# Projections of a transformer layer by seven block products, with attention moved beside the feed-forward

**Trace summary.** The page is one execution under the profiler, slowest core; times in us unless marked ns, Lnnn a source line. Parts: engine busy times, 40 slices in busy tenths (PEclk is TensorE's granted clock), DMA queues, the critical chain, the costliest instruction groups (busy, mean ns, idle before and its releaser), DMA issues.

```text
span 6342.4 us, 79289 instructions; the slowest of 8 cores (6332.1 to 6342.4 us)
## 1 busy us (share of the span) xinstructions
PE 6271.0 (99%) x30656; PEld 2974.2 (47%) x30656; DVE 2015.6 (32%) x4244; ACT 942.8 (15%) x1336; POOL 314.4 (5%) x598
## 2 busy tenths in 40 slices
PE   6999999999999999999999999999999999999999
PEld 3444444444444444444445454545454444444444
DVE  4322332232244444100143434343441333332000
ACT  3111111111111111000022222222221111110000
POOL 0000000000000000000000000000000000000000
PEclk9999999999999999999999999999999999999999
DMA  8555555555466566777666656565756444445554
GB/s 195 106 109 103 107 104 109 105 103 109 88 114 120 103 114 125 143 135 141 118 113 108 115 108 117 106 119 105 111 110 118 97 77 80 80 78 108 136 135 116
DMA packets 572636, 711.57 MB, mean 112 GB/s; under 512 B 422256, under 2 KB 455152, under 8 KB 522352
## 3 DMA queue, kind: packets, MB, share of 16 engines
q0 software_dynamic: 85536, 437.29, 40.2%
q1 hardware_dynamic: 486736, 269.21, 18.7%
HBM read 975.87 MB, written 67.11 MB: 164 GB/s over the span
## 4 chain that ended last, share of the span: by engine, by line
PE 98%; DMA 1%; DVE 0%; ACT 0%; issue 0%; SPq 0%; DVEq 0%; ACTq 0%
PE psp L620 45%; PE psf L758 14%; PE psu L710 9%; PE psz L729 9%; PE psg L701 9%; PE pso L661 4%; PE psf L769 3%; PE pss L640 2%; PE pss L645 2%; DMA x_in<-x 1%; DMA ptb<-pn 0%; PE pss L643 0%; DVE stats L819 0%; ACT xn L1034 0%; ACT big L1042 0%
## 5 line engine op out<-in xcount | busy, mean ns | idle before, releaser
L620 PE MATMUL psp<-big,wr 128*128 128x512 bf16 x13312 | 2953.5, 380 | 6.5 <-DMA big<-xn 5.2
L620 PEld LDWEIGHTS psp<-big,wr 128*128 128x128 bf16 x13312 | 1295.9, 98 | 1511.3 <-issue 16.2
L885 DVE TENSOR_SCALAR_CACHE_REDUCE sfb<-pss 128x512 f32<-128x512 f32 (+3 forms) x640 | 370.9, 609 | 1667.2 <-PE pss L645 1666.2
L710 PE MATMUL psu<-kv,wr 128*128 128x512 bf16 x2752 | 622.1, 379 | 0.0
L701 PE MATMUL psg<-kv,wr 128*128 128x512 bf16 x2752 | 622.0, 379 | 0.0
L729 PE MATMUL psz<-act,u2r 128*128 128x512 bf16 x2752 | 621.4, 379 | 0.0
L946 DVE SCALAR_TENSOR_TENSOR act<-psu,b_sb,silu 128x1024 bf16<-128x1024 f32 x172 | 220.8, 1283 | 1136.7 <-PE psu L710 1136.7
L758 PE MATMUL psf<-big,wr 128*128 128x512 bf16 x2048 | 452.5, 379 | 0.0
L758 PE MATMUL psf<-ot,wr 128*128 128x512 bf16 x2048 | 452.3, 379 | 0.0
L963 DVE TENSOR_TENSOR zacc<-zacc,psz 128x512 f32<-128x512 f32 x640 | 423.3, 683 | 36.1 <-PE psz L729 28.5
L729 PEld LDWEIGHTS psz<-act,u2r 128*128 128x128 bf16 x2752 | 269.3, 98 | 324.7
(11 more groups left out here) (52 smaller groups left out, 2667.6 us busy)
## 6 DMA issues: line engine op xcount, KB each, us to landing
wr<-wqkv POOLq DMA_DIRECT2D x192, 1024.0 KB, 8.4
wr<-v POOLq DMA_DIRECT2D x86, 1024.0 KB, 13.1
wr<-wo POOLq DMA_DIRECT2D x64, 1024.0 KB, 13.9
u2r<-u POOLq DMA_DIRECT2D x172, 256.0 KB, 9.4
x_in<-x SPq DMA_DIRECT2D x32, 1024.0 KB, 8.9
xres<-xt SPq DMA_DIRECT2D x64, 512.0 KB, 12.8
out<-outs SPq DMA_DIRECT2D x64, 512.0 KB, 6.4
osp<-ao SPq DMA_DIRECT2D x128, 128.0 KB, 1.8
```

Of the source, the lines that this page charges most:

```text
L620: ins = e.matmul(psp[:, p:p + 512], wr[:, w_at(W) + 128 * ic:w_at(W) + 128 * (ic + 1)], bigv[:, ic, 512 * c:512 * (c + 1)], start=(ic == 0 ...
L710: ins = e.matmul(psu[:, 512 * tc:512 * (tc + 1)], wr[:, o + RANK + 128 * r:o + RANK + 128 * (r + 1)], kv0v[:, r, 512 * tc:512 * (tc + 1)], ...
L885: e.tensor_scalar(sfb[:, so:so + w], pss[:, (x % 3) * 512:(x % 3) * 512 + w], 0.0, None, op0=ALU.add, op1=ALU.max, accum_out=mx[:, (f % 2) ...
```

**Timings so far.**

| | us |
|---|---|
| three runs | 6336.56, 7283.36, 7670.47 |
| median of the three | 7283.36 |
| lowest | 6336.56 |
| span of the profiled execution, slowest core | 6342.4 |
| cores of the profiled execution | 6332.1 to 6342.4 |
| TensorE busy | 6271.0 (99%) |
| VectorE busy | 2015.6 (32%) |
| ScalarE busy | 942.8 (15%) |
| chain that ended last | TensorE 98%, DMA 1% |

**Reference program.**

```python
# x: (8, 2048, 4096) float32; 16 heads of 256, rotary on the first 64; INTER 11008, RANK 1024
xn = layernorm(x)                                  # no scale, no shift, eps 1e-5
q, k, v = xn @ wq.T, xn @ wk.T, xn @ wv.T          # each 4096 x 4096
q, k = rotary(q), rotary(k)                        # pairs of the first 64 of each head
aw = softmax(where(causal, q @ k.T, -1e9) / 16)
attn = (aw @ v) @ wo.T                             # 4096 x 4096
P = xn @ U1                                        # 4096 x 1024
H = P @ V1 + b1                                    # 1024 x 22016
act = silu(H[..., :11008]) * H[..., 11008:]
out = x + attn + (act @ U2) @ V2 + b2              # 11008 x 1024, 1024 x 4096
```

**Change tried.** The products with wq, wk, wv, U1 and wo are made by Strassen's scheme of one level: a unit has 256 rows of the weight, 1024 tokens and 4096 inner elements, each cut in two, and is made of seven block products of 16 matmuls of 128x512 instead of eight. Five of seven need a sum of two weight blocks, made on VectorE from the loaded bfloat16 blocks one unit ahead; the sums of the activations are kept as seven operands. The results are put together in PSUM and with two float32 tiles (`dd`, `ee`) on VectorE. A half has 52 such units (rows of q, k, v sorted so that the rotary parts of four heads make a unit, then U1), then a mixed stage, then 16 units of wo with V2's product added. All of q, k, v goes through HBM. In the mixed stage TensorE does in each of 344 slots a quarter of a block of gate and up, up to two tiles of U2's product, and, in 256 slots and some more, scores and values. Silu is made of tanh and a scaled copy on ScalarE and a product on VectorE. The division by the row's sum stays on VectorE. For wo seven operands are loaded from HBM at the end of the mixed stage, and for the second half's projections seven others behind the last unit of the first half's wo. At the start all eight tiles of x are normalised and turned on TensorE, where four were before (the other four by DMA).

The diff, cut to its core (`c_unit` has the same head and then adds x, b2 and the banks for four result tiles):

```diff
+N_QI, N_QII, N_ROT, N_V, N_KI, N_KII, N_U1 = 8, 4, 8, 16, 8, 4, 4
...
+P_M4, P_M5, P_M1, P_M2, P_M3, P_M7, P_M6 = range(7)
+SUM_OF = {P_M5: 0, P_M1: 1, P_M2: 2, P_M7: 3, P_M6: 4}
+PRODUCT_OF = (P_M5, P_M1, P_M2, P_M7, P_M6)
+BANK_OF = {P_M4: 1, P_M5: 2, P_M1: 0, P_M2: 1, P_M3: 2, P_M7: 0, P_M6: 3}
...
-                for n in range(H):
-                    for t in range(24):
-                        w, c = qk_group(hf, n, t // 2)
-                        dense_half(12 * n + t // 2, 6 * n + w, c, t % 2)
-                        if n:
-                            attend(n - 1, t)
-                for t in range(4 * RC):
-                    dense_half(G_P + t // 2, W_U1 + t // 4, (t // 2) % 2, t % 2)
-                    if t < 24:
-                        attend(H - 1, t)
...
+            def switch_operands(U):
+                for k in range(7):
+                    e.wait_ge(prod, n_prod(U, k))
+                    e.dma_start(xopF[:, k, :].rearrange("q (j f) -> q j f", j=4),
+                                xop_d[k, :, :, :]).then_inc(xop_in[k], 16)
...
             def x_transposes():
-                for i in range(4):
+                for k in range(NT):
...
+                def product(k):
+                    if k == P_M4:
+                        e.wait_ge(r22.sem(U), r22.landed(U))
+                        lhs = raw_at(R22 + U % 2)
+                    elif k == P_M3:
+                        e.wait_ge(r11.sem(U), r11.landed(U))
+                        lhs = raw_at(R11 + U % 3)
+                    else:
+                        e.wait_ge(s_ok, n_sum(U, SUM_OF[k]))
...
+                    operand_in(k)
+                    if k == P_M2:
+                        e.wait_ge(m4_ok, U + 1)
+                    elif k == P_M3:
+                        e.wait_ge(d_ok, U + 1)
+                    elif k == P_M7:
+                        e.wait_ge(e_ok, U + 1)
+                    else:
+                        bank_free(BANK_OF[k])
+                    dst = bank(U, BANK_OF[k])
...
+                    for ic in range(KH):
+                        if c_stage:
+                            to, rhs = dst, xopC[:, k, ic, :]
+                        else:
+                            to = dst.rearrange("q (j s) -> q j s", j=4)
+                            rhs = xopA[:, k, :, ic, :]
+                        ins = e.matmul(to, lhs[:, 128 * ic:128 * (ic + 1)], rhs,
+                                       start=(first and ic == 0),
+                                       stop=(ic == KH - 1), skip_group_check=True)
+                    ins.then_inc(prod, 1)
...
+                for k in range(6):
+                    product(k)
+                if c_stage:
+                    z_part(0, 0, 0)
+                    e.wait_ge(e3_ok, U + 1)
+                    z_part(0, 1, 2)
+                product(P_M6)
+                if c_stage:
+                    z_part(1, 1, 3)
+                    e.wait_ge(e2_ok, U + 1)
+                    z_part(1, 0, 1)
...
+                for s in range(NS):
+                    gate_up(s)
+                    for z in z_tiles(s):
+                        z_tile(GROUP_OF[s // 4] - 1, z)
+                    t = s - S0
+                    if 0 <= t < T_END:
+                        for b in slot_blocks(hf, t):
+                            scores(t // 2, b)
+                        x, at = divmod(t - V_LAG, 4)
+                        if 0 <= x < ROWS // 2 and at < 2:
+                            values(x, at)
...
+                for k in range(NT):
+                    for part in range(4):
+                        tile_stats(0, k, x_in[k % 3], part)
+                    tile_moments(0, k)
+                    if k:
+                        x_evac(k - 1)
+                    if k and k % 2 == 0:
+                        for n in SUM_SLOTS:
+                            operand_sum(k // 2 - 1, n)
+                x_evac(NT - 1)
...
+            def weight_sum(U, j):
...
+                a11, a22 = raw_at(R11 + U % 3), raw_at(R22 + U % 2)
+                a12, a21 = raw_at(R12 + U % 2), raw_at(R21 + U % 2)
...
+                in0, in1, op = ((a11, a12, ALU.add), (a11, a22, ALU.add), (a21, a22, ALU.add),
+                                (a12, a22, ALU.subtract), (a21, a11, ALU.subtract))[j]
+                e.tensor_tensor(sum_at(n), in0, in1, op).then_inc(s_ok, 1)
...
+            def unit_head(U, c_stage):
+                nxt = next_unit(U)
+                e.wait_ge(m4_ok, U + 1)
+                e.wait_ge(prod, n_prod(U, P_M5))
+                e.tensor_tensor(dd[:, :], m4[:, :], bank(U, 2), ALU.subtract).then_inc(d_ok, 1)
+                weight_sum(nxt, 0)
+                if U and not is_c(U - 1):
+                    hf, a = divmod(U - 1, UH)
+                    if A_ROT <= a < A_V:
+                        e.drain()
+                        rotate(hf, a, 1)
+                e.drain()
+                e.wait_ge(prod, n_prod(U, P_M1))
+                e.tensor_tensor(ee[:, :], dd[:, :], bank(U, 0), ALU.add).then_inc(e_ok, 1)
+                weight_sum(nxt, 1)
+                e.drain()
...
+                unit_head(U, False)
+                c11, c22 = results(hf, a)
+                e.wait_ge(prod, n_prod(U, P_M7))
+                e.tensor_tensor(c11, bank(U, 0), dd[:, :], ALU.add).then_inc(c11_ok, 1)
+                weight_sum(nxt, 4)
+                e.drain()
+                if A_ROT <= a < A_V:
+                    rotate(hf, a, 0)
+                e.wait_ge(prod, n_prod(U, P_M6))
+                e.tensor_tensor(c22, bank(U, 3), ee[:, :], ALU.add).then_inc(c22_ok, 1)
...
+                def product(s):
...
+                    e.wait_ge(h.si_ok, x + 1)
+                    e.scalar_tensor_tensor(th[:, o:o + 512], th[:, o:o + 512], 1.0,
+                                           gh[:, o:o + 512], op0=ALU.add, op1=ALU.mult)
+                    e.drain()
+                    e.wait_ge(h.u_mm, x + 1)
+                    if c >= NC8:
+                        e.wait_ge(h.z_mm, NZ * (GROUP_OF[c - NC8] + 1))
+                    e.scalar_tensor_tensor(
+                        act[:, a:a + 512], psg[:, 512 * (s % 3):512 * (s % 3 + 1)],
+                        b1_sb[:, IC + c:IC + c + 1], th[:, o:o + 512],
+                        op0=ALU.add, op1=ALU.mult).then_inc(h.act_ok, 1)
...
+                for s in range(NS):
+                    if s % 2:
+                        product(s)
+                    for z in z_tiles(s):
+                        z_add(GROUP_OF[s // 4] - 1, z)
+                    t = s - S0
+                    if 0 <= t < T_END:
+                        for b in slot_blocks(hf, t):
+                            score_evac(t // 2, b)
+                        if t % 2 and 0 <= (t - 3) // 2 < ROWS:
+                            inverse((t - 3) // 2)
+                            norm((t - 3) // 2)
+                        m, at = divmod(t - 25, 16)
+                        if at == 0 and 0 <= m < H:
+                            o_sums(m)
...
+                    e.activation(th[:, o:o + 512], g, AF.Tanh, bias=b1h[:, c:c + 1], scale=0.5)
+                    e.activation(gh[:, o:o + 512], g, AF.Identity, bias=b1h[:, c:c + 1], scale=0.5
+                                 ).then_inc(h.si_ok, 1)
...
```

More of the change, by code:

```diff
@@ L24, with first_a, first_c, is_c @@
 NT = T // 128
-TCH = T // 512
-RP = 96
-GRP = 4
[L28 to L39, removed]
+KB = 1024
+KH = D // 256
+N_QI, N_QII, N_ROT, N_V, N_KI, N_KII, N_U1 = 8, 4, 8, 16, 8, 4, 4
+A_ROT = N_QI + N_QII
+A_V = A_ROT + N_ROT
+A_KI = A_V + N_V
+A_KII = A_KI + N_KI
+A_U1 = A_KII + N_KII
+UA = A_U1 + N_U1
+UC = DC // 2
+UH = UA + UC
+P_M4, P_M5, P_M1, P_M2, P_M3, P_M7, P_M6 = range(7)
+SUM_OF = {P_M5: 0, P_M1: 1, P_M2: 2, P_M7: 3, P_M6: 4}
+PRODUCT_OF = (P_M5, P_M1, P_M2, P_M7, P_M6)
+BANK_OF = {P_M4: 1, P_M5: 2, P_M1: 0, P_M2: 1, P_M3: 2, P_M7: 0, P_M6: 3}
+NSUM = 6
+R11, R22, R12, R21 = 0, 3, 5, 7
+NRAW = 9
+SUM_SLOTS = (P_M4, P_M1, P_M3, P_M7, P_M6)
+NC8 = 8
+NV1, NU2 = 5, 4
+GRP = 4
+NZ = 2 * RC
+GROUPS = [list(range(max(0, c), c + GRP)) for c in range(IC % GRP - GRP if IC % GRP else 0, IC, GRP)]
+GROUP_OF = {c: gi for gi, cs in enumerate(GROUPS) for c in cs}
+NS = 4 * IC
+S0 = 8
+ROWS = NT * H
+V_LAG = 10
+T_END = 2 * ROWS + 28
+NXT, NV2 = 6, 3
+LN_FIRST, LN_STEP = 20, 36
+LN_ORDER = [0, 4, 1, 5, 2, 6, 3, 7]
+def first_a(hf):
+    return hf * UH
+def first_c(hf):
+    return hf * UH + UA
+def is_c(U):
+    return U % UH >= UA
+def next_unit(U):
+    return None if U % UH == UA - 1 or U == NH * UH - 1 else U + 1
 def make_consts():
@@ L64, in landed @@
     def landed(self, i):
-        return 16 * (i // self.n + 1)
+        return self.each * (i // self.n + 1)
 class HalfSems:
@@ L73, in sem @@
             return ctx.enter_context(nc.semaphore(f"{name}{hf}"))
[L76 to L88, removed]
+        self.qk_ring = Ring(ctx, nc, f"qk{hf}_", 2, 128)
+        self.v_ring = Ring(ctx, nc, f"v{hf}_", 2)
         self.s_mm = sem("s_mm")
```

(212 more changed lines are left out.)

1529 lines of the change are left out of this document (826 added, 703 removed).

**Forecast.** The prediction took TensorE, busy 99% of the span, as the bound; its terms were 6336 - 483 + 40 + 30 + 15 + 80 = 6018 us, and it predicted 6025 us, range 5920 to 6210.

**Effect.** Change in run time: -3.2%.

| | before | after |
|---|---|---|
| median of all executions, us | 7313.27 (6 runs) | 6637.44 (6 runs) |
| lowest, us | 6336.56 | 6139.04 |
| ratio after to before | | 0.9684, 95% interval 0.9654 to 0.9714 |
| median span of the four cores of one die, full clock, us | 6335.0 | 6118.1 |

The two medians hold executions in which the cores of a die were granted a lower TensorE clock; the ratio leaves these out, and the profile after is read on core 0, whose die had the full clock (its span is 6133.1 us, that of core 1 6101.9). The kernel is faster by 3.2%, where 4.9% (6336 to 6025 us) was forecast. Against the lowest times, 6139 us lies within the forecast range of 5920 to 6210; the median of all six executions does not.

A forecast was written before the change was run, and what follows sets the result against it.

The forecast's parts named there:

- Matmuls saved: Projections and output product: seven products for eight take away 2176 matmuls, about 483 us, all on the path.
- The price of 222 ns: Time the forecast took for one TensorE matmul of 512 columns, in the projections, output product and mixed stage.
- Longer start: Kernel start: all eight x tiles prepared before the first product, where four were enough; 40 us more.
- Operands between the halves: Between the halves: seven operands, 14.7 MB, load in 50 us, partly hidden by products; 30 us lost.
- Other stage changes: The other three changes of stage: 15 us lost.
- VectorE in a projection unit fits: Projection units: VectorE's 10 to 16 us, up to 24 in rotary units, fit in TensorE's 25 us.
- The upper figure: Projection units: 2.3 us as the most one VectorE weight sum of 128x2048 would take.
- Stalls in the mixed stages: Attention beside the feed-forward: VectorE's work comes in bursts and, with two banks, a lag stops TensorE; 80 us allowed.
- 13% of room: Second half, two slots of attention beside feed-forward: VectorE needs 7.2 us against TensorE's 8.3 us.

**Why the prediction was right in direction and too large.**

The forecast was a gain of 311 us (6336 to 6025); the lowest times went from 6337 to 6139 us, a gain of 3.2% with an interval of 2.9 to 3.5%. **The main cause of the missing time is the order of the weight loads in the mixed stages, where the projections are over and attention runs beside the feed-forward: they come in bursts that delay the transposing DMA. With the loads only put in another order, all else kept, the kernel took 5984.6 us instead of 6139.0.** Term by term, by the stages of one core of each trace (before 6340.6 us, after 6133.1):

- *Matmuls saved: 483 us forecast, 470 us found.* The count of 2176 was right. The price of 222 ns was a group's busy time divided by its count, and where groups alternate the overlap of neighbours is counted in both: the groups of the kernel before add up to 6788 us where TensorE was busy 6271. A pure stretch shows 5824 matmuls in 1259.0 us, 216.2 ns.
- *Longer start: 40 us forecast, 39 found* (70.5 to 109.7 us until the first product). One reading was off: of the first 80 us TensorE was busy 24.9, so it lost 55 and not some 60.
- *Operands between the halves: 30 us forecast, 21 found* (1280.5 us for the second half's projections, 1259.0 for the first's); TensorE waited 18.8 us there for these loads.
- *Other stage changes: 15 us forecast, 23 found*: the output stages took 509.6 and 511.8 us where an eighth off the wo products leaves 497 and 501.
- *VectorE in a projection unit fits: right.* It was busy 577 of 1259 us, TensorE without a gap; a weight sum took 1.22 us, against 1.2 to 2.3 forecast. The upper figure does not follow from the rows named for it: an addition on a bank of 512 took 0.683 us, which makes 2.7 for 2048.
- *Stalls in the mixed stages: 80 us forecast, 180 found, and for another reason.* This is the step that failed. The forecast weighed VectorE's work against TensorE's, found 13% of room in the second half, and put the risk there. But 135 of the 180 us were lost in the first half, where rows are short, and the second half lost 45. VectorE was busy 923 of 1297 us in the second mixed stage, 71%, and its amount of work was not the bound: with the weight loads in another order and this work unchanged the stalls went, and with 201.5 us of it moved to ScalarE instead the kernel took 6174.9 us, 36 more. The stalls came once in 16 slots. In the one followed here GpSimd's queue, in order, stood 48.6 us behind one load whose buffer was not free, then sent six, 3 MB. For 12 us the DMA engines took one weight packet (324 to 358 ns) for one transpose packet (about 30 ns), and two transposes took 22.7 and 18.5 us where the median is 3.4; VectorE waited 12.8 us for its buffer, TensorE 6.8 us for VectorE. The same queue also made rows of V1 late, for which TensorE waited 30.4 us in both stages. The sum had no term for two DMA streams in one stage: before, attention ran beside projections and the bursts of the feed-forward met no transpose of probabilities; only 2 of 256 of these took over 10 us then, and 48 in the changed kernel. The bursts were there before (38.3 us of waiting, then six loads, every 41.4 us), and four of the 16 transposes of tokens beside them took 15.4 to 18.6 us, with no engine waiting. So the missing term could be read ahead.
- *The clock.* The stalls brought stretches of 3.4 to 13.7 us at a granted clock of 0.5, the level of 1.2 GHz; in the first mixed stage the core was at it for 99 us in all, with the loads in the new order for 14 us. So a stall cost more than its gap: in the first mixed stage 109 us were idle, and TensorE's busy time fell from 1056 to 1026 us when the stalls went. The forecast had no term for this.

The small misses (13 and 8 us to one side, 9 and 1 to the other) leave 11 us; the other 100 us of the missing gain are stalls. That the lowest time still lay within the forecast range of 5920 to 6210 says nothing for the step on the mixed stages: the room left there was meant for VectorE.

Seen from the other side, with the burst gone the two mixed stages took 1047 and 1250 us on that core, and need 1031 and 1252 by the estimate from the stages before (feed-forward 891, attention 140 and 361). The overlap of attention with the feed-forward then costs little, 1 to 36 us in the first mixed stage over all cores, and 6133 - 5959 = 174 us of this core's span come back, with the clock and with the stage behind. Shown by runs: that the order of the weight loads causes the stalls, that the late transposes move with the phase of attention against the groups of weights (rows 6 and 7 of a head became 4 and 5 with attention four slots later), and that the wait goes to whichever engine divides. Also shown: the division is better on VectorE here. With the loads in the new order the kernel took 5984.6 us with the division there and 6081.3 with it on ScalarE; the trace puts this down to ScalarE, in order, delaying silu, for which VectorE waited 276.8 us in the second mixed stage (21.1 with the division on VectorE). Read from the trace and not tried by itself: that the one-for-one turn of packets, and not some other share of the DMA engines, is what slows the transposes. Not separated either: how much came back through the transposes and how much through the V1 rows, as the new order mends both. The 35 us between the cores of that run in the first mixed stage (1032 to 1067) were not followed up.

**What to carry to other kernels.**

When work moves from one stage to another, list the DMA streams that now meet there, not only the engines' loads: here a queue of big packets slowed one of small packets though the DMA engines were busy only 0.74 of the stage, and the trace before showed such late transposes where nobody waited for them. In an in-order queue put a load that must wait for its buffer behind the loads that need not, or, as here, a steady stream becomes a burst with the period of the wait. And a product's price is best taken from a stretch that holds only this product.

**What the hardware showed that was not expected.**

- Two DMA queues with work got packets one for one (182 and 182 in 4 us) with packets of 324 ns and 30 ns; of the transposing DMAs, with a median of 3.4 us in the first half, the longest took 24.8 us on core 0.
- The issue of a plain DMA on SyncE's queue behind such a transpose took 12.49 us, where the next ones took about 0.5.
- With a gap of 6.8 us in TensorE's work came 6.8 us at a granted clock of 0.5, and 15 such stretches on one core kept the mean clock of 1048 us of a stage at 0.96. In one execution with attention four slots later, four cores, of both dies, were granted 0.81 from 2450 or 2484 us to the end: on core 0 the output stage took 605.2 us instead of 509.6. The other four had 0.81 from some 115 to 4500 us.
